# Second raw-weight buffer, a later slot fill and moved scatters in a two-layer attention and expert kernel

### Which function is being tuned?

```python
x = x + xattn0(layernorm(x), ctx)      # 16 heads of 8
x = x + ffn0(layernorm(x))             # gelu, 512 hidden: 8 experts, top 2 with softmax, one shared expert
x = x + xattn1(layernorm(x), ctx)      # 16 heads of 64
x = x + ffn1(layernorm(x))             # 352 hidden, as below

scores = xt @ Wg.T                     # ffn1
topk_scores, topk_idx = top_k(scores, 2)
gate = silu(einsum('td,ehd->teh', xt, W1))
up = einsum('td,ehd->teh', xt, W2)
y = einsum('teh,edh->ted', gate * up, W3)
w = einsum('tke,tk->te', one_hot(topk_idx, E), topk_scores)
out = einsum('te,ted->td', w, y)
```

### What does the change do?

It does three things. The first two weight loads of the first layer, and the two small bias loads, are issued ahead of the fill of `slots` (the second load waits until the first expert is split). The second layer's raw weights alternate between `w_raw` and `ct`, each with a semaphore of its own, with two loads at the start and the load of expert e+2 after the store of expert e. The scatters of a group leave units 14, 15 (and 0, 1 of the next group) for units 1 to 4 of the next group; those of the third group, two tiles of which were scattered in units 62 and 63, all come behind the last unit.

```diff
@@ route_at
-    if u <= 1:
-        return [(g - 1, ("dispatch", 2 + u))] if g > 1 else []
-    steps = {11: ["logits"], 12: [0, 1, 2, 3, 4], 13: [8, "ranks"], 14: ["places", ("dispatch", 0)],
-             15: ["plan", ("dispatch", 1)] if g == NG - 1 else [("dispatch", 1)]}
+    if 1 <= u <= BPG:
+        return [(g - 1, ("dispatch", u - 1))] if g > 1 else []
+    steps = {11: ["logits"], 12: [0, 1, 2, 3, 4], 13: [8, "ranks"], 14: ["places"], 15: ["plan"] if g == NG - 1 else []}
@@ Sparse.__init__
-                self.w_in, self.rounded, self.raw_split = s("w_in"), s("rounded"), s("raw_split")
+                self.raw = [w_raw, ct]
+                self.w_in = [s("w_in_a"), s("w_in_b")]
+                self.rounded, self.raw_split = s("rounded"), s("raw_split")
@@ sparse_split (the low half reads X.raw[e % 2] too)
-                    p.wait_ge(X.w_in, 16 * (e + 1))
+                    p.wait_ge(X.w_in[e % 2], 16 * (e // 2 + 1))
                     until(p, X.kept[e % 2], 16 * (e // 2))
-                p.tensor_tensor(w_hi[e % 2][:, c], w_raw[:, c], zeros[:, 0:X.cols // 2], ALU.add).then_inc(X.rounded, 1)
+                p.tensor_tensor(w_hi[e % 2][:, c], X.raw[e % 2][:, c], zeros[:, 0:X.cols // 2], ALU.add).then_inc(X.rounded, 1)
@@ sparse_sync
-            load_weights(sp, X, 0)
+            def load_raw(e):
+                sp.dma_start(X.raw[e % 2][:, 0:X.cols], a["w_1"][e * 128:(e + 1) * 128, :]).then_inc(X.w_in[e % 2], 16)
+
+            load_raw(0)
+            load_raw(1)
             for e in range(E):
                 sp.wait_ge(X.raw_split, 2 * e + 2)
                 sp.dma_start(w_split[e * 128:(e + 1) * 128, :], w_both[e % 2][:, :].bitcast(F32)).then_inc(X.kept[e % 2], 16)
-                if e + 1 < E:
-                    load_weights(sp, X, e + 1)
+                if e + 2 < E:
+                    load_raw(e + 2)
@@ sparse_pool
-            for piece in (2, 3):
+            for piece in range(BPG):
                 dispatch_pool(p, NG - 1, piece)
@@ SyncE's program
+            load_weights(sp, X0, 0)
+            load_weights(sp, X0, 1)
+            for i in range(2):
+                sp.dma_start(b1[i][:, :], a["b1"][i * 128:(i + 1) * 128]).then_inc(X0.bias_in[i], 16)
             sp.wait_ge(blanked, 1)
             sp.dma_start(slots.rearrange("b (r c) -> (b r) c", c=ROW).rearrange("(p n) c -> p n c", p=128),
...
-            load_weights(sp, X0, 0)
-            load_weights(sp, X0, 1)
-            for i in range(2):
-                sp.dma_start(b1[i][:, :], a["b1"][i * 128:(i + 1) * 128]).then_inc(X0.bias_in[i], 16)
```

More of the change, by code:

```diff
@@ L1454, in sparse_split @@
                 if chunk == 0:
-                    p.wait_ge(X.w_in, 16 * (e + 1))
+                    p.wait_ge(X.w_in[e % 2], 16 * (e // 2 + 1))
                     until(p, X.kept[e % 2], 16 * (e // 2))
-                p.tensor_tensor(w_hi[e % 2][:, c], w_raw[:, c], zeros[:, 0:X.cols // 2], ALU.add).then_inc(X.rounded, 1)
+                p.tensor_tensor(w_hi[e % 2][:, c], X.raw[e % 2][:, c], zeros[:, 0:X.cols // 2], ALU.add).then_inc(X.rounded, 1)
                 return
             p.wait_ge(X.rounded, 2 * e + chunk + 1)
-            p.tensor_tensor(w_lo[e % 2][:, c], w_raw[:, c], w_hi[e % 2][:, c].bitcast(F32),
+            p.tensor_tensor(w_lo[e % 2][:, c], X.raw[e % 2][:, c], w_hi[e % 2][:, c].bitcast(F32),
                             ALU.subtract).then_inc(X.raw_split, 1)
         def sparse_sync(sp, X):
-            load_weights(sp, X, 0)
+            def load_raw(e):
+                sp.dma_start(X.raw[e % 2][:, 0:X.cols], a["w_1"][e * 128:(e + 1) * 128, :]).then_inc(X.w_in[e % 2], 16)
+            load_raw(0)
+            load_raw(1)
             for e in range(E):
```

### Where does the old version spend its time?

How to read it: one execution, slowest core, us unless ns; L and a number is a source line. 1 busy time by engine, 2 the same in 40 slices (tenths; PEclk the granted TensorE clock), 3 DMA queues, 4 the chain that set the end, 5 groups by cost and what they waited for, 6 DMA issues and landing times.

```text
span 870.2 us, 15594 instructions
## 1 busy us (share of the span) xinstructions
PE 721.0 (83%) x4446; PEld 539.3 (62%) x4446; DVE 586.9 (67%) x1430; ACT 536.7 (62%) x1707; POOL 381.8 (44%) x356
## 2 busy tenths in 40 slices
PE   4663798878799999999998999797998977769980
PEld 2231444545577778777686777664876857759880
DVE  4741879696768877777887775764586574737664
ACT  1660566565566798888786875553576561437760
POOL 4733757573312222222501565656645243254451
PEclk9985989999999999999999999988999997879995
DMA  7995000000114111111100033222210005589944
GB/s 182 148 147 81 2 25 1 1 1 1 49 50 138 73 43 43 72 72 72 74 1 2 1 123 112 78 78 99 81 53 26 2 4 176 186 297 313 340 158 145
DMA packets 42267, 77.20 MB, mean 89 GB/s; under 512 B 5548, under 2 KB 32432, under 8 KB 37328
## 3 DMA queue, kind: packets, MB, share of 16 engines
q1 hardware_dynamic: 39696, 72.06, 29.3%
q0 software_dynamic: 2496, 4.24, 1.4%
HBM read 53.37 MB, written 23.82 MB: 89 GB/s over the span
## 4 chain that ended last, share of the span: by engine, by line
PE 52%; DVE 19%; issue 12%; DMA 6%; POOL 5%; ACT 3%; SPq 0%; DVEq 0%; POOLq 0%; ACTq 0%
PE bank L679 8%; PE bank L681 7%; PE bank L680 7%; PE bank L750 5%; PE bank L771 4%; PE bank L785 3%; DMA y<-slots 3%; PE bank L1283 3%; PE bank L1284 3%; PE bank L1285 3%; PE bank L811 3%; DVE xn L323 2%; DVE hl__x L1346 2%; POOL p L953 2%; DVE negmax L985 2%
## 5 line engine op out<-in xcount | busy, mean ns | idle before, releaser
L883 ACT ACTIVATE p<-bank,negmax 128x128 f32<-128x128 f32 x512 | 181.0, 374 | 75.5 <-DVE negmax L985 74.8
L953 POOL TENSOR_TENSOR p<-p,rtotal 128x512 f32<-128x512 f32 x128 | 134.8, 1059 | 71.9 <-DVE rtotal L992 71.7
L985 DVE TENSOR_REDUCE negmax<-bank 128x4 f32<-128x512 f32 x128 | 87.8, 687 | 110.3 <-PE bank L771 60.6
L1346 DVE TENSOR_TENSOR hl__x<-h__x,hh__x 128x512 fp32r<-128x512 f32 x144 | 116.4, 824 | 37.7 <-ACT hh__x L1335 36.1
L1333 ACT ACTIVATE h__x<-bank,b 128x512 f32<-128x512 f32 x144 | 99.1, 688 | 44.7 <-PE bank L681 24.4
L785 PEld LDWEIGHTS bank<-ident,p 128*128 128x128 f32 x512 | 64.2, 146 | 96.0 <-POOL p L953 61.1
L785 PE MATMUL bank<-ident,p 128*128 128x128 f32 x512 | 81.7, 284 | 46.5 <-POOL p L953 45.0
L883 ACT ACTIVATION_READ_ACCUMULATOR p<-bank,negmax 128x1 f32 x512 | 109.4, 214 | 0.0
L1335 ACT ACTIVATE hh__x<-bank,b 128x512 fp32r<-128x512 f32 x144 | 98.0, 681 | 0.0
L701 ACT ACTIVATE k_hi<-bank 128x512 fp32r<-128x512 f32 x64 | 38.2, 599 | 85.0 <-PE bank L681 83.7
L1207 POOL TENSOR_TENSOR w_both<-w_raw,zeros 128x512 fp32r<-128x512 f32 x18 | 26.3, 1463 | 141.1 <-PE bank L1285 100.0
(11 more groups left out here) (195 smaller groups left out, 1786.7 us busy)
## 6 DMA issues: line engine op xcount, KB each, us to landing
halves<-w_split SPq DMA_DIRECT2D x13, 1088.0 KB, 7.2
w_both<-w_split SPq DMA_DIRECT2D x10, 1088.0 KB
w_split<-w_both SPq DMA_DIRECT2D x8, 1088.0 KB, 5.0
slots<-blank SPq DMA_DIRECT2D x1, 8450.0 KB, 64.4
gate__x<-gate_rows SPq DMA_DIRECT2D x7, 1024.0 KB, 4.8
w_raw<-in_w SPq DMA_DIRECT2D x9, 512.0 KB, 4.1
w_raw<-in_w SPq DMA_DIRECT2D x8, 544.0 KB, 5.9
y<-slots SPq DMA_DIRECT2D x23, 130.0 KB, 5.3
```

The lines of the kernel that those rows point to most:

```text
L883: ins = act.activation(A.p[n % SLOTS][:, j * 128:(j + 1) * 128], bank[n % 2][:, j * 128:(j + 1) * 128], ACT.Exp, bias=negmax[:, col:col + ...
L953: p.tensor_tensor(pr, pr, rtotal[:, s:s + 4].rearrange("p (h o) -> p h o", o=1).to_broadcast([128, 4, 128]), ALU.mult).then_inc(A.normed, 1)
L985: v.tensor_reduce(negmax[:, s:s + 4], bank[n % 2][:, :].rearrange("p (h s) -> p h s", h=4), AX_X, ALU.max, negate=True).then_inc(A.maxed, 1)
L1346: v.tensor_tensor(X.h_lo[r][:, :], X.h[r][:, :], X.h_hi[r][:, :].bitcast(F32), ALU.subtract).then_inc(X.lo_done, 1)
```

### How long did it take before?

| | |
|---|---|
| median of three runs | 868.16 us |
| the profiled execution's own time | 871.96 us |
| its span | 870.2 us |
| PE busy | 721.0 us (83%) |
| DVE, ACT, POOL busy | 586.9, 536.7, 381.8 us |
| chain that ended last | PE 52%, DVE 19%, issue 12%, DMA 6%, POOL 5%, ACT 3% |

### What happened to the run time?

The kernel now needs 4.3% less time.

The changed kernel took 828.8 us, the median of four runs (827.89 to 831.7), beside 866.63 us for the kernel before (now the median of four, 861.71 to 870.71); the ratio is 0.9572 with a 95% interval of 0.9514 to 0.9629. On a second occasion it took 828.14 us beside 869.52 us (0.9551, 0.9491 to 0.9612). The profiled execution took 829.22 us, its span is 827.4 us.

A forecast was written before the change was run, and what follows sets the result against it. It took TensorE's waits for GpSimd's normalization in both attentions as the time to win: 21 us at the fill plus 9 us in the second attention minus 2 us for scatters, 28 us, from 868 to 840 us, range 829 to 852 us.

The forecast's parts named there:

- The wait at the fill: First attention: GpSimd stands 24.8 us at the first weight split; with the load ahead, TensorE gets back about 21 us.
- The gain in the second attention: Second attention: second buffer and earlier-ready places give 9 us of the 12.8 us TensorE waits for the normalization.
- a discount: Second attention: only 9 us of TensorE's 12.8 us wait counted as gain, since routing on VectorE stays where it was.
- most of GpSimd's waits lie in its slack: Second attention: GpSimd waits 33.1 us for raw weights and 17.2 us for places, TensorE only 12.8 us for the normalization.
- The scatters behind the last unit: Second attention's end: four scatters moved ahead of the row fetches cost at most 5.2 us, counted as 2 us.
- the fill slows the steady units under it: First attention, slower side: fill traffic costs more than the 21.9 us stall; 30 us slowing gives 881 us; slower chance 0.02.

### Why was the prediction right about the direction and some 10 us short?

The change made the kernel faster by 37.8 us (866.63 to 828.8 us, ratio 0.9572), where 28 us were predicted and 840 us as the time; 828.8 us lies just beyond the lower end of the range, 829 to 852 us. The main cause is that two kinds of stalls of GpSimd, behind which TensorE stood idle, were taken away: one at the fill in the first attention, worth about 17 us, and several in the second attention, worth about 20 us.

1. **The wait at the fill**, in which GpSimd stood for a weight load issued behind the fill of `slots`, was predicted to be lost time of TensorE, 21 us of it. The mechanism was right. One weight load, queued behind the fill, landed after 64.9 us in the kernel before, while the nine such loads took 3.9 us in the median once it was ahead. This row of the kernel before (0 to 90 us) shows the load behind the fill:

```profile
w_raw<-in_w SPq DMA_DIRECT2D x1, 512.0 KB, 64.9
```

   The Trainium skill says in "DMA: Bandwidth & Descriptors", section "Queues, rings and completion order", that on each DMA engine the descriptors of a ring are consumed in their order; this trace agrees, 64.9 us against 3.9 us. The size was a little high. With only the weight loads put ahead of the fill the kernel took 851.14 us beside 868.69 us, and with the fill alone put back into the changed kernel 844.65 us beside 828.14 us: 17.5 and 16.5 us. The trace that the prediction read had a long fill (64.4 us, and TensorE waited 21.9 us); another execution with the fill in the same place had 58.3 us and 15.6 us.

2. **The gain in the second attention** is the term that was sized wrong, at less than half. The prediction took 9 us of the 12.8 us that TensorE was seen waiting for GpSimd's normalization, a discount because the routing on VectorE stays where it was. Between the traces the last experts' first row turn (TensorE turning the first rows fetched from `slots`) came 20.3 us earlier: at 711.1 us with only the weight loads ahead of the fill, at 690.8 us with all of the change. From 711.1 us the second raw-weight buffer alone brought it forward by 10.3 us and the moved scatters alone by 12.5 us, 2.5 us being shared. Three things were missed. The 12.8 us were counted from 490 to 700 us; over the whole second attention, 472 to 724 us, TensorE waited 17.3 us for the normalization. Next to nothing of it stayed (0.9 us, of TensorE's weight load), so the discount had no ground: over that stretch TensorE's idle time fell by 14.5 us (27.5 to 13.0 us). And its busy time fell by 9.5 us more (224.5 to 215.0 us) with the same work, as the granted clock rose from 0.94 to 0.99. Behind most stalls the clock was at its lower level, and the work there ran slower: from 556 to 565 us TensorE was busy for 5.5 of 9 us, and in the 4 us behind that it was granted 0.57. The row of waits shows only the idle part. Of these 24 us about 4 us, at the last unit, were not kept, as point 4 shows.

3. **That most of GpSimd's waits lie in its slack** was right for the early ones: three of 15.2 us in all, from 500 to 550 us, cost TensorE 0.4 us and left no lasting difference between the kernels. Later ones were on the path. From 470 to 700 us, with only the waits for weights left TensorE still waited 4.2 us for the normalization, with only the waits for the scatters' places left 12.3 us, with both 18.5 us. The waits for weights cost more than TensorE's 4.2 us: taking them away too brought the first row turn forward by 7.8 us (698.6 to 690.8 us).

4. **The scatters behind the last unit** were expected to cost 2 us. They cost nothing. In both kernels the third group's eight scatters begin when their places are known, and that moment sets the row fetch. The chain of waits of the kernel before (start, length, what ran), between the places and the last scatter:

```profile
714.93 0.18 DVE place L501
...
715.91 0.39 POOL slots L511
...
724.61 0.98 POOL slots L511
```

   And of the kernel after:

```profile
672.16 0.34 DVE spot L497 x2
...
673.50 0.35 POOL slots L510
...
682.51 5.33 DMA slots<-xn,place
```

   Before, the chain turned to the transfer of the last scatter at 725.89 us, 10.0 us after the first scatter of the chain at 715.91 us; after, at 682.51 us, 9.0 us after 673.50 us. Four scatters more stand behind the last unit, but no more behind the places. For the same reason the stall that they had made in the last unit (4.5 us of TensorE's waits for the normalization) was not won either: the changed kernel's last normalization starts 49.6 us ahead (718.26 and 668.66 us), its first row turn 42.8 us ahead.

5. **That the fill slows the steady units under it** was the fear for the slower side. In the changed kernel's trace the fill runs from 87 to 142 us. The stretch around that, from the start of GpSimd's 24th to that of its 42nd normalization, took 57.3 to 62.1 us in the five traces with the fill under it, and 60.4 and 59.0 us in the two where the fill had ended before. No run shows a loss from it.

What stays open is the scatter of a few us between executions of one kernel (863.43 to 871.61 us for the kernel before on one occasion). In the kernels that wait for the fill, its length differed by 6.1 us between two traces; that it moved the times of the other runs is likely and not shown, and the four runs of the changed kernel with the fill put back lay within 2.3 us. The stretch of the last experts took 135.1 to 139.7 us in the seven traces, and why it differs wasn't tried.

### What carries over to other kernels?

Where an in-order engine does side work between the steps of a pipeline, a wait in the side work is free only as long as the engine that it feeds still has prepared work; look for the wait of the fed engine, not of the one that waits. Where that wait is real and no other path ends as late (the places at the last unit did here), count it whole and add what the lower clock behind it costs: the busy time with the same work sank by 9.5 us here beside 14.5 us of idle time. And a wait whose length hangs on a bulk transfer should be read from more than one execution before it goes into a sum: one had 24.8 us, another 18.5 us.

### What did the runs show of the hardware that was not expected?

The same fill of 8450 KB, issued at 12 us, took 64.4 us in one trace and 58.3 us in another, of two kernels whose programs are the same up to there; issued at 87 us it took 55.2 us. And the fill ran under 55 us of the first attention of the changed kernel without a visible wait for it.
